# First layer of the next group moved behind the attention of chunks 2 and 3, its operands loaded a group ahead, and a reordered first group

## The chip, the cores and the metric

The kernel runs on one core of a Trainium2 chip. The metric is device time in microseconds of one execution. The time of the kernel before is the median of three runs.

## The reference

There are 64 batch rows `b` of 64 tokens with 512 features. Two residual layers follow each other:

```
w  = L0_weights[itok]                       # one 64x64 matrix per batch row
x1 = x + einsum('bct,bcd->bdt', x, w)       # first layer, mixes the 64 tokens
q, k, v = x1 Wq^T, x1 Wk^T, x1 Wv^T         # 16 heads of 32 features
q = q * min(cond, 4)                        # one factor per batch row
attn = softmax(causal(q k^T / sqrt(32)))    # 64x64 per head and batch row
out = x1 + (attn v) Wo^T
```

All of it is float32.

## The kernel before, in words

**Tiling.** The 64 batch rows are cut into 8 groups (g = 0 to 7) of 8 rows, that is 512 tokens. The feature axis is cut into four chunks of 128 (c = 0 to 3, four heads each), the tokens of a group into four pairs of batch rows (p = 0 to 3). Every float32 product of a projection is made of three matmuls of split operands (a high and a low part, tiles ending in `_h` and `_l`): `product` (L776 to L785) issues 12 matmuls of 512 columns for each filling of a PSUM bank.

**PSUM.** `work` and `av` hold two banks each and `score` four. The first layer (`half_layer`, L742) and the scores (`scores`, L828) of chunks 0 and 1, and of chunks 2 and 3, all write `score`, so each of these three must wait until the one before has been read: the first layer by the copies to SBUF (`x1_copy`, L377, on ScalarE), the scores by the mask additions (`mask_scores`, L556, on VectorE). The attention products (`attend`, L855) write `av`. In the first group the fillings go through four banks by a table written out by hand (`FIRST`, L36), as `av` is free then.

**Order.** Each engine runs a list written by hand. TensorE (`section`, L907), for a group g: q0 k0 q1 k1, attention of chunks 2 and 3 of group g-1, q2, scores of chunks 0 and 1, k2 q3, first layer of group g+1, k3 v0, scores of chunks 2 and 3, v1 v2 v3, the four output projections of group g-1 (L822), attention of chunks 0 and 1 of group g. The first layer waits at L762 (L760 in group 0) until chunks 0 and 1 are masked. VectorE scales the queries (`q_scale`, L548), masks, takes row maxima and sums, transposes in 32x32 blocks (`turn_x1` L534, `turn_prob` L574, `turn_wv` L503), makes the low parts (`x1T_lo` L541, `wv_lo` L509, `attn_lo` L581, `weight_low` L484) and adds the residual (L591). ScalarE copies and takes exponentials (`exp`, L400). GpSimd subtracts the row maxima (`shift`, L320) and multiplies by the reciprocal sums (`normalise`, L325), both on a chunk of 128x1024.

**SyncE's queue** (`section`, L263) issues nearly all transfers in order: once both halves of the first layer of group g are done (`layer_full`), x of group g+1 (`load_x`, L209, four transfers into the single buffer `x_sb`), two of the eight matrices (`load_one_w`, L196, one transfer each into `w_sb`, whose address is read from `idx`), the probabilities of chunks 2 and 3 of group g-1 (`move_prob`, L240, four transfers), the other six matrices, then the 16 transfers that finish the transposition of x1 (`move_x1T`, L228), the probabilities of chunks 0 and 1, and the four stores of group g-1 (`store`, L247). The loop over the groups is a hardware loop here, with addresses from a register.

**Start.** Transfers are issued by SyncE, ScalarE and GpSimd (L252 to L261, L347 to L356, L307). TensorE runs warm-up matmuls on the identity (`warm_up`, L940), transposes the first slice of Wq, runs both halves of the first layer of group 0 and transposes x1 on itself (`transpose_x1_0`, L766). VectorE makes the low part of the first slice of Wq (L701) before it adds the identity to the matrices (`add_eye_0`, L517). ScalarE's first activation comes after its transfers. Wv goes to its transposed place through the tile `x1T`: 32x32 blocks on VectorE, 16 transfers (`move_wv`, L236), then `wv_hi` (L372) and `wv_lo`. In group 0 the transfers of `x1T` for group 1 wait for `wv_low` (L231).

## Time and profile before

| what | value |
|---|---|
| median of three runs | 457.81 us (456.54 to 458.42) |
| the profiled execution | 457.46 us |
| its span, first to last instruction | 455.6 us |
| TensorE busy | 439.2 us, 96% |
| VectorE, ScalarE, GpSimd busy | 286.7, 129.8, 130.4 us |
| mean granted TensorE clock | 0.996 of full |

The profile shows instructions with start and duration in microseconds from the first instruction. Consecutive matmuls overlap, so the cost of a block is read from start to start. A wait in the table of waits is idle time of an engine and the work that ended it. In the rows, PE is TensorE, DVE VectorE, ACT ScalarE, POOL GpSimd; SPq and ACTq are the instruction queues of SyncE and ScalarE as they issue transfers.

### The profile page before, as it was taken

To read this page: it belongs to the slowest core of one execution; us is meant where nothing else is said; L and a number is where in the kernel's file an instruction comes from. 1 tells how busy PE (TensorE), PEld (TensorE's weight loads), DVE (VectorE), ACT (ScalarE), POOL (GpSimd) and SP (SyncE) were. 2 spreads that over 40 slices of the span, in tenths; PEclk is the share of its full clock that TensorE was granted. 3 is DMA by queue.
4 is the path that set the end of the run, shared out by engine and by line. 5 is a ranking of instruction groups with operands and counts; after the bars stand their busy time and mean duration, and the time that the engine had idled before them with its cause. 6 is when DMAs were issued, how large, how long until landed. Compare 5 with 4: busy or idle time off the path is not lost.

```text
span 455.6 us, 13688 instructions
## 1 busy us (share of the span) xinstructions
PE 439.2 (96%) x5876; PEld 349.6 (77%) x5876; DVE 286.7 (63%) x352; ACT 129.8 (28%) x207; POOL 130.4 (29%) x79
## 2 busy tenths in 40 slices
PE   6997999999999999999998999999999999999997
PEld 6783777878777888778886688877888788888885
DVE  2647996577627775296643867367762867447742
ACT  1324461245112341142311532123502423122400
POOL 2102460156003450054300642024600543015600
PEclk9998999999999999999999999999999999999999
DMA  6960254014350244303451044501443034300232
GB/s 182 307 172 15 49 137 102 9 24 109 114 133 9 53 110 151 71 3 76 135 154 25 6 95 131 145 10 43 120 142 79 4 71 129 81 3 1 71 119 92
DMA packets 39961, 39.68 MB, mean 87 GB/s; under 512 B 9090, under 2 KB 25570, under 8 KB 39906
## 3 DMA queue, kind: packets, MB, share of 16 engines
q1 hardware_dynamic: 38626, 37.13, 30.9%
q10 hardware_dynamic: 1088, 1.62, 1.1%
q8 instruction: 46, 0.75, 0.7%
q0 software_dynamic: 192, 0.10, 0.1%
q14 instruction: 9, 0.07, 0.1%
HBM read 13.66 MB, written 8.39 MB: 48 GB/s over the span
## 4 chain that ended last, share of the span: by engine, by line
PE 70%; SPq 11%; DVE 8%; DMA 6%; issue 3%; POOL 1%; ACT 1%; DVEq 0%
PE work L783 41%; PE work L822 18%; PE score L849 4%; SPq L224 4%; PE av L864 4%; DMA beta<-in_cond_dram 2%; SPq L212 2%; PE score L746 2%; DMA probT<-probT 2%; SPq L199 1%; SPq L198 1%; DVE rowmax L566 1%; DVE rowsum L570 1%; DVE prob L559 1%; DVE turned_x L538 1%
## 5 line engine op out<-in xcount | busy, mean ns | idle before, releaser
L322 POOL TENSOR_TENSOR prob<-prob,rowmax 128x1024 f32<-128x1024 f32 x32 | 62.1, 1941 | 253.1 <-DVE rowmax L566 253.1
L327 POOL TENSOR_TENSOR prob<-prob,rowinv 128x1024 f32<-128x1024 f32 x32 | 63.0, 1970 | 35.8 <-DVE rowinv L572 35.7
L359 ACT ACTIVATE KT<-work 128x512 f32<-128x512 f32 x30 | 18.0, 599 | 121.0 <-PE work L783 121.0
L559 DVE TENSOR_TENSOR prob<-score,mask 128x1024 f32<-128x1024 f32 x32 | 38.9, 1218 | 20.8 <-PE score L849 20.8
L570 DVE TENSOR_REDUCE rowsum<-prob 128x16 f32<-128x1024 f32 x32 | 38.6, 1206 | 17.4 <-ACT prob L402 17.4
L783 PE MATMUL work<-x1T_h,wkT_l 128*128 128x512 f32 x120 | 48.4, 404 | 0.0
L783 PE MATMUL work<-x1T_h,wqT_l 128*128 128x512 f32 x116 | 47.1, 406 | 0.9 <-DVE x1T_l L543 0.9
L783 PE MATMUL work<-wvT_h,x1T_l 128*128 128x512 f32 x120 | 47.7, 398 | 0.0
L783 PE MATMUL work<-x1T_h,wkT_h 128*128 128x512 f32 x120 | 46.8, 390 | 0.0
L783 PE MATMUL work<-x1T_l,wkT_h 128*128 128x512 f32 x120 | 46.8, 390 | 0.0
L783 PE MATMUL work<-wvT_h,x1T_h 128*128 128x512 f32 x120 | 46.8, 390 | 0.0
L783 PE MATMUL work<-x1T_l,wqT_h 128*128 128x512 f32 x116 | 45.3, 391 | 1.5 <-issue 1.5
L783 PE MATMUL work<-wvT_l,x1T_h 128*128 128x512 f32 x120 | 46.7, 390 | 0.0
L783 PE MATMUL work<-x1T_h,wqT_h 128*128 128x512 f32 x116 | 45.3, 391 | 0.0
L822 PE MATMUL work<-woT_h,attnT_l 128*128 128x512 f32 x112 | 43.8, 391 | 0.9 <-DVE x L594 0.9
L551 DVE TENSOR_TENSOR QT<-work,beta 128x512 f32<-128x512 f32 x30 | 20.7, 691 | 37.4 <-PE work L783 37.3
L822 PE MATMUL work<-woT_l,attnT_h 128*128 128x512 f32 x112 | 43.6, 389 | 0.0
L822 PE MATMUL work<-woT_h,attnT_h 128*128 128x512 f32 x112 | 43.6, 389 | 0.0
L578 DVE STREAM_TRANSPOSE probT<-prob 128x1024 f32<-128x1024 f32 x32 | 38.6, 1224 | 6.3 <-PE av L864 5.3
L566 DVE TENSOR_REDUCE rowmax<-prob 128x16 f32<-128x1024 f32 x32 | 39.0, 1219 | 1.0
L585 DVE TENSOR_TENSOR attnT_l<-av,attnT_h 128x512 fp32r<-128x512 f32 x28 | 18.0, 683 | 34.0 <-ACT attnT_h L359 34.0
L594 DVE TENSOR_TENSOR x<-work,x 128x512 f32<-128x512 f32 x32 | 21.9, 684 | 25.1 <-PE work L822 25.1
(108 smaller groups left out, 697.8 us busy)
## 6 DMA issues: line engine op xcount, KB each, us to landing
probT<-probT SPq DMA_DIRECT2D x64, 128.0 KB, 2.3
out_dram<-x SPq DMA_DIRECT2D x32, 256.0 KB, 2.0
x_sb<-in_x_dram SPq DMA_DIRECT2D x30, 256.0 KB, 4.2
x1T<-turned_x SPq DMA_DIRECT2D x112, 64.0 KB, 2.0
prob<-in_L_cond_Wk_dram SPq DMA_DIRECT2D x2, 512.0 KB, 8.8
x<-in_L_cond_Wv_dram SPq DMA_DIRECT2D x1, 1024.0 KB, 9.5
x<-in_L_cond_Wo_dram SPq DMA_DIRECT2D x1, 1024.0 KB, 6.1
x1T<-V SPq DMA_DIRECT2D x16, 64.0 KB, 2.0
```

Source lines behind the costliest of these rows:

```text
L224: sp.dma_start(x1T[k * B32:(k + 1) * B32, :, i * P:(i + 1) * P], turned[i * B32:(i + 1) * B32, k:R * C:R, :, :].rearrange("q c p b -> q c ...
L322: nc.gpsimd.tensor_tensor(prob[:, c], prob[:, c], broadcast(rowmax, c), ALU.subtract).then_inc(shifted, 1)
L327: nc.gpsimd.tensor_tensor(prob[:, c], prob[:, c], broadcast(rowinv, c), ALU.mult).then_inc(normed, 1)
L551: nc.vector.tensor_tensor(QT[:, c, :].rearrange("q (b s) -> q b s", b=GB), bank_of(sec, f).rearrange("q (b s) -> q b s", b=GB), beta[:, ba ...
L559: nc.vector.tensor_tensor(prob[:, c].rearrange("q (r p) k -> q r p k", r=R), score[:, :, n * 256:(n + 1) * 256].rearrange("q r (p k) -> q ...
L566: nc.vector.reduce_max(rowmax[:, c, :], prob[:, c], AX_X).then_inc(maxed, 1)
L570: nc.vector.reduce_sum(rowsum[:, c, :], prob[:, c], AX_X).then_inc(summed, 1)
L578: nc.vector.transpose(probT[:, c % 2, 1:3, :].rearrange("q h (s k) -> q h s k", k=B32), prob[:, c].rearrange("q s (h k) -> q h s k", h=2)) ...
L594: nc.vector.tensor_tensor(gens[gen][:, p, :], bank_of(sec, f), gens[gen][:, p, :], ALU.add).then_inc(emptied[sec.bank(f)], 1)
L783: last = nc.tensor.matmul(bank, left[a](c), right[b](c), start=(n == 0), stop=(n == 3 * C - 1))
L822: last = nc.tensor.matmul(bank, a[:, c, p * P:(p + 1) * P], w[:, c, :], start=(c == 0 and a is low), stop=(c == C - 1 and w is wT_h["wo"] ...
L849: last = nc.tensor.matmul(score[b2 * HALF:(b2 + 1) * HALF, r, (c % 2 * PAIRS + p) * S:(c % 2 * PAIRS + p + 1) * S], QT[r * HD:(r + 1) * HD ...
```

## The change

**TensorE, groups 1 to 6:** the first layer of group g+1 stands right behind the attention of chunks 2 and 3 of group g-1; then q2, k2, scores, q3, k3, v0, scores. It now waits for the masks of group g-1, and the scores of chunks 0 and 1 wait for the copies of the first layer. Group 7 has the same order without a first layer.

**Loads:** x and the matrices of group g+2 are issued in section g (group 0 issues those of 1 and 2), between the probabilities of chunks 2 and 3, which go first now, and `move_x1T(g + 1)`. SyncE's loop is unrolled in the program.

**VectorE, ScalarE:** the identity is added, and x1 copied and turned, earlier in the section.

**Group 0:** Wv is moved through `attnT_h` and no longer through `x1T`; `wv_lo` stands behind the turning of x1, and `wv_hi` behind the high part of Wk's third slice; `sum_rows(0, 3)` stands behind `x1T_lo`. `wo3` and `v3` change banks, and attention waits for V pair by pair. The start has fewer warm-ups, another order of its transfers (those of Wq's later slices go from ScalarE's queue to SyncE's, beta goes ahead of the large ones), a small activation that brings the table load ahead of ScalarE's matrix loads, and the first layer's two halves with the transpositions of x1 between them.

```diff
@@ tensor @@
-                    pe.wait_ge(masked, g * C - 2).then_inc(layering, 1)
+                    pe.wait_ge(masked, (g - 1) * C)
...
             def section(sec):
                 attend(g - 1, 1)
-                project_T(sec, "q", 2)
-                scores(sec, 0)
-                project_T(sec, "k", 2)
-                project_T(sec, "q", 3)
                 if not sec.last:
                     first_layer(g + 1)
+                project_T(sec, "q", 2)
+                project_T(sec, "k", 2)
+                scores(sec, 0)
+                project_T(sec, "q", 3)
                 project_T(sec, "k", 3)
...
-            def attend(g, n):
+            def attend(g, n, ready=None):
...
-                for c in (2 * n, 2 * n + 1):
-                    for p in range(PAIRS):
+                for p in range(PAIRS):
+                    if ready is not None:
+                        ready(p)
+                    for c in (2 * n, 2 * n + 1):
...
             def first_section(sec):
-                first_q(sec)
+                first_q(sec, 0)
+                transpose_weight(sec, "wq", 1)
+                first_q(sec, 1)
...
-                pe.wait_ge(emptied[sec.bank("wo2")], sec.filled("wo2"))
-                all_v(sec)
-                attend(0, 0)
+                for f in ("wo2", "wo3"):
+                    pe.wait_ge(emptied[sec.bank(f)], sec.filled(f))
+                attend(0, 0, lambda p: pe.wait_ge(emptied[sec.bank(f"v{p}")], sec.filled(f"v{p}")))
...
-            warm_up(14)
+            warm_up(8)
             first_layer_0(0)
-            first_layer_0(1)
             transpose_x1_0(0)
             transpose_x1_0(1)
-            transpose_weight(section_first, "wq", 1)
+            first_layer_0(1)
@@ sync @@
             def move_x1T(g):
-                if isinstance(g, int) and g == 1:
-                    sp.wait_ge(wv_low, C)
-                else:
+                if not (isinstance(g, int) and g == 1):
                     sp.wait_ge(x1T_low, g * C)
...
             def section(sec, gen):
                 if sec.first:
+                    sp.wait_ge(layer_full, 2)
+                    load_x(1)
+                    load_w(1, W1_SP, [w_loaded] * GB)
                     sp.dma_start(raw["wo"], w_chunks["wo"]).then_inc(raw_loaded["wo"], 16)
                     move_wv()
+                    sp.wait_ge(layer_full, 4)
+                    load_x(2)
+                    load_w(2, range(1), [w_loaded] * GB)
+                    move_x1T(1)
+                    move_prob(0, 0)
+                    load_w(2, range(1, GB), [w_loaded] * GB)
+                    return
+                move_prob(g - 1, 1)
+                if g + 2 < G:
+                    sp.wait_ge(layer_full, 2 * g + 4)
+                    load_x(g + 2)
+                    load_w(g + 2, range(GB), [w_loaded] * GB)
+                if not sec.last:
                     move_x1T(g + 1)
                 move_prob(g, 0)
@@ scalar @@
             act.dma_start(x_sb[HALF:P, 0], x_v[0, 1, :, 0]).then_inc(x0_loaded[0], 16)
+            act.wait_ge(ident_ready, 1)
+            nc.scalar.activation(first_use[:, :], ident[0:1, 0:1], ACT.Copy)
             act.wait_ge(idx_loaded, 16)
-            for b in W0_ACT[:2]:
+            for b in W0_ACT:
                 load_one_w(act, 0, b, w0_loaded[b])
             act.dma_start(x_sb[HALF:P, 1], x_v[0, 1, :, 1]).then_inc(x0_loaded[1], 16)
...
                 attn_hi(g - 1, 3)
+                if not sec.last:
+                    for p in range(PAIRS):
+                        x1_copy(g + 1, (gen + 1) % GENS, p)
                 k_copy(sec, 2)
                 exp(g, 0)
...
+                k_copy(sec, 3)
                 exp(g, 1)
@@ vector, group 0 @@
                 q_scale(sec, 2)
-                wv_lo(0)
-                wv_lo(1)
                 mask_scores(0, 0)
                 mask_scores(0, 1)
                 weight_low(sec, "wk", 2)
                 max_rows(0, 0)
                 q_scale(sec, 3)
                 max_rows(0, 1)
-                wv_lo(2)
-                wv_lo(3)
                 weight_low(sec, "wk", 3)
                 for p in range(PAIRS):
                     turn_x1(1, 1, p)
+                for c in range(C):
+                    wv_lo(c)
                 sum_rows(0, 0)
...
                 weight_low(sec, "wo", 3)
-                sum_rows(0, 3)
                 for c in range(C):
                     x1T_lo(1, c)
+                sum_rows(0, 3)
@@ vector, start @@
-            weight_low(section_first, "wq", 0)
             dve.wait_ge(eye_ready, 2)
             add_eye_0(0)
+            weight_low(section_first, "wq", 0)
             add_eye_0(1)
```

## Rows read from the trace of the kernel before

**Rows 1.** The page, busy time of the engines and their share of the span.

```profile
PE 439.2 (96%) x5876; PEld 349.6 (77%) x5876; DVE 286.7 (63%) x352; ACT 129.8 (28%) x207; POOL 130.4 (29%) x79
```

**Rows 2.** Waits of TensorE: who ended them, us in total, times, longest.

```profile
PE work L783 <- issue: 1.5, 1, 1.5
PE av L864 <- DMA probT<-probT: 1.1, 2, 0.6
...
PE av L864 <- ACT V L359: 0.9, 1, 0.9
PE work L822 <- DVE x L594: 0.9, 1, 0.9
```

**Rows 3.** A stretch: length, busy us (instructions) of each engine, clock, DMA share, GB/s.

```profile
40.80:42.00 1.20, 1.20 (x8) 0.55 (x12) 1.20 (x2) 0.00 (x0) 0.00 (x0) 0.55 0.00 0
```

**Rows 4.** Timeline of group 0, VectorE and GpSimd: start, us, what.

```profile
38.30 2.35 DVE L559 TENSOR_TENSOR prob<-score,mask 128x1024 f32<-128x1024 f32 x2
...
42.46 4.21 POOL L322 TENSOR_TENSOR prob<-prob,rowmax 128x1024 f32<-128x1024 f32 x2 [24.00 <-DVE rowmax L566]
...
44.83 2.39 DVE L511 TENSOR_TENSOR wvT_l<-x1T,wvT_h 128x512 fp32r<-128x512 f32 x1
...
47.74 2.48 DVE L538 STREAM_TRANSPOSE turned_x<-x 128x512 f32<-128x512 f32 x4
```

**Rows 5.** Timeline of the start, several engines.

```profile
5.26 0.77 ACTq L352 DMA_DIRECT2D x_sb<-in_x_dram  x1
...
8.49 1.28 ACT L359 ACT_TABLE_LOAD   x1 [8.49 <-issue]
9.78 0.60 ACT L359 ACTIVATE wqT_h<-work 128x512 fp32r<-128x512 f32 x1
...
11.36 1.95 PE L746 MATMUL score<-x_sb,w_sb 64*64 64x512 f32 x16 [2.09 <-DVE w_sb L521]
...
19.56 0.60 PE L739 MATMUL av<-ident,prob 128*128 128x128 f32 x4
```

**Rows 6.** Line 352, the last quarter of x of group 0: issue to landing.

```profile
DMA to landing us min/median/max: 4.5/4.5/4.5
```

**Rows 7.** Timeline of TensorE and ScalarE in the middle of group 0.

```profile
36.42 2.19 ACT L359 ACTIVATE wvT_h<-x1T 128x512 fp32r<-128x512 f32 x4 [5.98 <-DMA x1T<-V]
...
40.80 3.61 PE L746 MATMUL score<-x_sb,w_sb 64*64 64x512 f32 x16 [3.36 <-DVE prob L559]
```

**Rows 8.** Timeline of VectorE where group 1 begins.

```profile
66.69 4.21 DVE L543 TENSOR_TENSOR x1T_l<-x1T,x1T_h 128x512 fp32r<-128x512 f32 x4
...
73.11 0.65 DVE L551 TENSOR_TENSOR QT<-work,beta 128x512 f32<-128x512 f32 x1
```

**Rows 9.** SyncE's queue (two rows) and ScalarE, groups 0 and 1.

```profile
16.85 4.28 SPq L199 DMA_DIRECT2D w_sb<-in_L_cond_weights_dram  x4
...
97.90 12.52 SPq L224 DMA_DIRECT2D x1T<-turned_x  x16
...
111.86 2.20 ACT L359 ACTIVATE x1T_h<-x1T 128x512 fp32r<-128x512 f32 x4 [0.97 <-DMA x1T<-turned_x]
```

**Rows 10.** The chain that ended last, in groups 6 and 7: start, us, what.

```profile
336.59 11.12 PE work L783 x48
...
349.24 2.94 PE work L783 x12
...
353.78 5.66 PE work L783 x24
359.44 1.88 PE score L746 x16
361.32 5.66 PE work L783 x24
...
389.28 11.12 PE work L783 x48
```

**Rows 11.** Timeline of VectorE in the last group.

```profile
423.75 1.24 DVE L578 STREAM_TRANSPOSE probT<-prob 128x1024 f32<-128x1024 f32 x1
```

More of the change, by code:

```diff
@@ L116, in cond_attention_kernel @@
         idx = sb("idx", [1, B], I32)
+        first_use = sb("first_use", [1, 1])
         beta = sb("beta", [P, B])
@@ L285, in section @@
                         store(sec, g - 1, (gen - 1) % GENS, p)
-                elif not sec.first:
+                else:
                     for p in range(PAIRS):
@@ L291, in _ @@
             section(section_first, 0)
-            with sp.Fori(1, G - GENS, GENS) as g:
-                for i in range(GENS):
-                    section(steady(g + i), (1 + i) % GENS)
+            for g in range(1, G - 1):
+                section(steady(g), g % GENS)
             section(section_last, (G - 1) % GENS)
@@ L646, in section @@
                 attn_lo(g - 1, 1)
+                if not sec.last:
+                    add_eye(g + 1)
                 q_scale(sec, 1)
@@ L649, in section @@
                 attn_lo(g - 1, 3)
+                if not sec.last:
+                    turn_x1(g + 1, (gen + 1) % GENS, 0)
+                    turn_x1(g + 1, (gen + 1) % GENS, 1)
                 q_scale(sec, 2)
+                if not sec.last:
+                    turn_x1(g + 1, (gen + 1) % GENS, 2)
+                    turn_x1(g + 1, (gen + 1) % GENS, 3)
                 mask_scores(g, 0)
@@ L785, in product, with first_q @@
                 last.then_inc(full[sec.bank(f)], 1)
[L787 to L798 removed]
+            def first_q(sec, half):
+                bank = bank_of(sec, "q0")
+                if half == 0:
+                    pe.wait_ge(emptied[sec.bank("q0")], sec.before("q0"))
+                pe.wait_ge(x1T_low, 2 * half + 2)
+                t = slice(half * 256, (half + 1) * 256)
+                for j in range(C):
+                    for w, xT in ((wT_l, x1T_h), (wT_h, x1T_l), (wT_h, x1T_h)):
+                        last = nc.tensor.matmul(bank[:, t], w["wq"][:, j, 0:P], xT[:, j, t],
+                                                start=(j == 0 and w is wT_l),
+                                                stop=(j == C - 1 and w is wT_h and xT is x1T_h))
+                if half == 1:
+                    last.then_inc(full[sec.bank("q0")], 1)
             def project_T(sec, kind, c):
@@ L834, in scores @@
                     pe.wait_ge(emptied[sec.bank(f)], sec.filled(f))
-                if n == 0:
-                    if not sec.first:
-                        pe.wait_ge(masked, g * C)
-                    pe.wait_ge(x1_copied, g * PAIRS + 2)
-                    if sec.first:
-                        pe.wait_ge(x1_0_copied, 2)
-                elif sec.last:
+                if n == 0 and sec.first:
+                    pe.wait_ge(x1_copied, 2)
+                    pe.wait_ge(x1_0_copied, 2)
+                elif n == 0 and sec.last:
+                    pe.wait_ge(masked, g * C)
+                elif n == 0:
+                    pe.wait_ge(x1_copied, g * PAIRS + PAIRS + 2)
+                elif sec.first:
+                    pe.wait_ge(x1_copied, PAIRS + 2)
+                else:
                     pe.wait_ge(masked, g * C + 2)
-                else:
-                    pe.wait_ge(x1_copied, g * PAIRS + PAIRS + 2)
                 for c in (2 * n, 2 * n + 1):
```

83 lines of the change are left out of this document (23 added, 60 removed).

## The prediction

> **What bounds the kernel.** I read four views in order. The page says that TensorE is busy for 439.2 of 455.6 us, 96% [rows 1]: the other engines matter only where TensorE waits for them or for a transfer. The table of waits and the timeline then list what it waits for: 3.36 us before the first layer of group 1 [rows 7], 2.09 us before the one of group 0 [rows 5], 1.5 us with no cause shown, 1.1 us for probabilities, 0.9 us each for V and for a residual [rows 2], and what the slow `x1T_lo` cost q0 of group 1 [rows 8]. The stretches add one loss that no wait shows: after the 3.36 us without work the granted clock is 0.55, the lower level of 1.2 GHz [rows 3]. Last, the chain in group 6, which has no wait: it is TensorE alone, 52.7 us from 336.59 to 389.28 [rows 10]. Such a group can only lose switches between kinds of matmul; the rest is in group 0 and in a few late transfers.
>
> I go through the new order in time, with durations from rows.
>
> **1. The start.** Before, the first layer begins at 11.36 us, right after the identity was added; that stood behind the low part of Wq, this behind ScalarE's high part at 9.78, and this behind the table load at 8.49, which had waited for ScalarE's transfers [rows 5]. Now the table load runs from about 2.1 to 3.4. ScalarE's matrix loads come 0.7 us later and every 1.26 us (I take 4.28 us for four and 0.5 us for the last [rows 9]), so its last quarter of x is issued at about 7.15 instead of 5.26. The first half of the layer can start near 8.5, but the second needs that quarter: 7.15 + 4.5 [rows 5, 6] = 11.65. It ran as the second part of a block from 11.36 to 13.31 and is now at about 11.7. Copies and transpositions of the first half are done by then, so half as much follows it. I step through it: copy 12.9 to 13.4, two transpositions to 14.5, the first half of q0 and Wq's transposition to 16.5, the second half to 18.0, against 19.56 for the end of q0 before [rows 5]. **Gain 1.5** (0 if the transfers land 1.5 us later, 2.5 if ScalarE issues on while the table loads). The table load costs what its row shows, 1.28 us, and the activation follows at once [rows 5].
>
> The Trainium skill (ScalarE: Activation LUTs, What ACT_TABLE_LOAD costs) adds a drain of about 1.4 us to each load. By that, an estimate, the quarter would come 1.4 us later and this gain would be 0.1. The trace has no such gap behind its table load, so the sum goes by the row.
>
> **2. The first layer of group 1** waited for the masks, and these for `wv_lo`, which waited for Wv's copies at 36.42 [rows 4, 7]. Without that the two masks start when the scores end (32.6) and take 2.3 us [rows 4]: done at 34.9. TensorE is ready at 37.3 - 1.5 = 35.7. So the wait goes, with 0.8 us of slack, and the clock stays. Start to start the gap was 40.8 - 37.3 = 3.5 us (the wait of 3.36 is counted from the modelled end of the last matmul), and the layer took 3.5 us instead of 1.9 [rows 7, 10]: **gain 3.5 + 1.7 = 5.2**, and 0.25 us that k3 then waited for Wk's low part at 47.1.
>
> **3. What is late next: Wv.** `wv_lo` now stands behind the turning of x1, and that behind Wk's last low part, which follows the four copies of the layer. Layer half done 36.9, four copies of 0.5 us, high part 39.6, low part 40.2, four turns 2.4 us [rows 4], four `wv_lo` at 0.64 us: 45.2. Two of them had taken 1.6 us on average beside GpSimd, one alone 2.39 [rows 4]; GpSimd, whose two subtractions take 4.21 us [rows 4], is through with its subtractions by 40.5, so I take the short ones. TensorE reaches v0 at 44.1 (k2, k3, one transposition after 37.6). **A new wait of 1.1.** Bounds: 0 if ScalarE is 1 us faster, 2.6 if `wv_hi` (36.42 less 1.5, for 2.2 us) delays the copies by another 1.5.
>
> **4. End of group 0.** V's last copy cost 0.9 us [rows 2]; attention now starts on pairs 0 to 2 without it, but needs the bank of `wo3`, whose low part I put 0.3 us late: **gain 0.55**. SyncE issues x of group 2 and a matrix (37.8 to 41.7) ahead of the 16 x1T transfers, whose blocks are turned only at 42.6: free; those end at 53.1, the probabilities land at 57.5, before attention at 59.5. Then q0 of group 1 lost 1.2 us to `x1T_lo`, slow at 4.21 us for four beside GpSimd [rows 8]. Now GpSimd idles there, as `sum_rows(0, 3)` comes later; the first low part is still 0.7 us late: **gain 0.5**.
>
> **5. The price of that.** `sum_rows(0, 3)`, the normalisation, `turn_prob` of chunks 2 and 3 and the first `q_scale` now follow each other after `x1T_lo`: 63.8, + 1.5, + 2.0, + 1.2 = 68.5, so the scaling ends at 69.15 instead of 73.76 [rows 8]. It gains 4.6 us, TensorE by then about 7, and q1 needs that bank at 67.6. **A new wait of 1.55** (0 to 2.5). Behind it stand only q1 and what follows.
>
> Group 0 and this: 1.5 + 5.2 + 0.25 - 1.1 + 0.55 + 0.5 - 1.55 = **5.3**.
>
> **6. Steady groups.** SyncE sends the probabilities of chunks 2 and 3 first; before, x and two matrices stood ahead. They are turned at about 2.4 us into a section, landed by 7.5, needed at 11.1: the 1.1 us of two waits [rows 2] and a small one go, **gain 1.2**. The first layer needs masks of the group before, long done. Its copies end at about 16 us into the section, the scores that need them start at 20.3; the turns, `add_eye` and `q_scale` fit between. Loads cover: issued from 14.7, needed a section later. The order has one restart less: q2, scores, k2 q3, layer, k3 v0 took 2.94 + 1.60 + 5.66 + 1.88 + 5.66 [rows 10], where a filling right behind another takes 2.72 to 2.81 and one behind something else 2.86 to 2.94. That is 0.2 us a group, **gain 1.3** over seven (0 to 1.3).
>
> **7. SyncE in a section.** After the layer at 14.7: four x transfers 2.7, eight matrices from 18.3 to 27.6, at the pitch of an unrolled stretch, 4.28 us for four [rows 9]; then 16 transfers of x1T, 10.4 us, landing at about 40.5. ScalarE wants them at 42 (its last exponential hangs on v3, which does not move). In group 1 they took 12.52 us, landed 1 us late [rows 9], and cost the 0.9 us at the residual [rows 2]: **gain 0.85**, with 1.5 us of slack.
>
> **8. The last group.** Scores of chunks 0 and 1 come 2.7 us later, which delays the turning of chunk 1, before at 423.75 [rows 11], by 1.1 us; its transfers landed 0.65 us ahead of the attention. **Loss 0.5** (0 to 0.9).
>
> **Sum.** 5.3 + 1.2 + 1.3 + 0.85 - 0.5 = 8.15 us. From the profiled execution, 457.46 us (span 455.6 and 1.86 around it), that gives 449.3 us. It stands 0.35 us under the median of 457.81, which I do not correct for. The 1.5 us without a cause [rows 2] I leave in.
>
> **Rivals.**
> A, the forecast: 449.3 us, **0.60**.
> B, the clock falls at the start. Six warm-ups less, and between 7.4 and 14.5 us TensorE works about half the time; before, it sat idle for 2.09 us in one piece and the layer after it still took 1.95 us [rows 5], but 3.36 us brought the clock down [rows 3]. The gaps now are each under 1.1 us, which speaks against it. If it falls, the layer, the transpositions and much of q0 double: about 2.5 us, 451.8 us, **0.14**. The Trainium skill (TensorE: Matmul & The Clock Gate, Part 1) has the gate follow how busy the array has been recently, which speaks for this case.
> C, the start gains nothing, as ScalarE's loads wait longer behind the table load or land later: 450.8 us, **0.12**.
> D, slower. The x1T transfers end late in every section, because x and eight matrices now stand ahead of them. It decides from a landing at 42 us into the section; at 44 each of six sections loses 0.87 + 1.3 = 2.2 us, 13 us in all: 462 us. For it: SyncE's hiccups, 12.52 us for 16 transfers once. Against it: 1.5 us of slack by pitches of the trace. **0.07**, split 0.04 slower and 0.03 within the bound for a smaller delay.
> E, the change doesn't do what it says in group 0: the masks are still late behind something else and the layer still waits: 5.2 us back, 454.5 us, **0.07**, of which 0.02 within the bound.
>
> **Numbers.** A measurement of this kernel can tell about 0.5%, or 2.3 us, from no change. Faster by more: 0.60 + 0.14 + 0.12 + 0.05 = 0.91; within: 0.03 + 0.02 = 0.05; slower: 0.04. Low end: A with the start at its good bound (1.0), without the first new wait (1.1), with half of the second (0.7) and no loss in the last group (0.5) gives 446.0. High end: A with its waits at their bad bounds (1.5 + 0.95 + 0.4) gives 452.2, and B with the first of them 453.3; I take 453.5. D and most of E stay out.
>
> **What would show it.** No wait of TensorE for `prob` before the second first layer, and that layer in 1.9 us at a clock of 1.00 (step 2); q0 of group 0 ending at 18 (1); waits for `wv_lo` before the first v0 and for the `QT` scaling before q1 of group 1 (3, 5); none for probabilities in groups 1 to 6, perhaps one in group 7 (6, 8); x1T landed before ScalarE's exponentials end (7). The prediction is wrong if a steady group takes over 53 us, or if the layer of group 1 still waits.

## The result, and the profile after

| | before | after |
|---|---|---|
| median | 457.43 us (4 runs, 456.54 to 458.42) | 447.01 us (4 runs, 446.71 to 447.50) |
| the profiled execution | 457.46 us | 446.71 us |
| its span | 455.6 us | 444.9 us |
| mean granted TensorE clock | 0.996 | 1.000 |

The kernel after takes 0.977 of the time before (95% interval 0.975 to 0.980). The forecast was 449.3 us with a range of 446.0 to 453.5: the direction and the range hold, and the forecast is 2.3 us too high.

The page of the kernel after, busy time against [rows 1]:

```profile
PE 432.9 (97%) x5864; PEld 347.7 (78%) x5864; DVE 281.7 (63%) x352; ACT 129.6 (29%) x208; POOL 128.9 (29%) x79
```

TensorE is busy 6.3 us less although it computes the same products. Some 3.7 us of that are in group 0: the six warm-ups fewer (12 records) took 1.9 us, and the layer of group 1, which ran at the lower clock before, took 1.7 us more. Another 2.6 us are in groups 1 to 6, where a switch between kinds of matmul counts as busy. The other 4.4 us of the 10.7 us by which the span shrank are idle time. Its table of waits (us in total, times, longest), against [rows 2]:

```profile
PE work L786 <- DVE QT L554: 1.2, 1, 1.2
PE work L827 <- issue: 1.0, 1, 1.0
PE work L786 <- DVE wvT_l L514: 0.9, 1, 0.9
...
PE av L872 <- DMA probT<-probT: 0.7, 2, 0.4
PE work L786 <- DVE x1T_l L546: 0.6, 1, 0.6
```

No wait of the first layer for `prob` is left, none for V and none for the residual. Behind the start two are new, and both were in the prediction: `wvT_l` before the first V product and the `QT` scaling before q1 of group 1. The two for probabilities are 0.35 us before the attention of group 0 and 0.37 us in the last group.

The cut into stretches puts places on the gain. The columns are length, then busy us of PE, PEld, DVE, ACT and POOL, clock, DMA share and GB/s. The borders are the starts of q0 of group 1 and of group 7, which before stood at 67.89 and 389.21 us:

```profile
0.00:61.60 61.60, 55.48 (x665) 44.46 (x665) 40.36 (x60) 25.46 (x43) 18.68 (x22) 1.00 0.66 169
61.60:377.10 315.50, 314.25 (x4320) 251.63 (x4320) 206.15 (x251) 91.00 (x146) 95.03 (x49) 1.00 0.31 80
377.10:444.90 67.80, 63.14 (x889) 51.56 (x880) 35.18 (x42) 13.12 (x20) 15.20 (x8) 1.00 0.20 60
```

| stretch | before | after | difference |
|---|---|---|---|
| to q0 of group 1 | 67.89 | 61.60 | -6.3 |
| group 1 | 54.80 | 53.94 | -0.9 |
| groups 2, 3, 4, 5, 6 | 53.29, 53.23, 54.44, 52.87, 52.69 | 52.37, 52.20, 52.45, 52.38, 52.18 | -0.9, -1.0, -2.0, -0.5, -0.5 |
| group 7 and the end | 66.4 | 67.8 | +1.4 |

Group 4 holds before's 1.5 us without a cause, and the last stretch after's 1.0: that wait moved, it did not go.

**The start.** The timeline of the kernel after, several engines, against [rows 5], and under it one row of the chain that ended last:

```profile
2.07 1.28 ACT L356 ACT_TABLE_LOAD   x1 [2.07 <-issue]
3.24 0.53 ACTq L198 DMA_DIRECT2D w_sb<-in_L_cond_weights_dram  x1
...
6.17 0.65 ACTq L360 DMA_DIRECT2D x_sb<-in_x_dram  x1
6.70 0.66 SPq L255 DMA_DIRECT2D x_sb<-in_x_dram  x1
...
11.50 1.09 PE L749 MATMUL score<-x_sb,w_sb 64*64 64x512 f32 x8 [0.48 <-DMA x_sb<-in_x_dram]
...
17.53 0.60 PE L742 MATMUL av<-ident,prob 128*128 128x128 f32 x4
```

```profile
6.70 4.66 DMA x_sb<-in_x_dram
```

ScalarE's queue issued its first matrix load at 3.24 us, before its table load had ended at 3.35, and its quarter of x at 6.17, not 7.15. The quarter that counted is SyncE's, issued last at 6.70 and landed 4.66 us later. Group 0 was through with q0 at 17.53 instead of 19.56.

**Group 0 and the beginning of group 1**, TensorE, VectorE, SyncE's queue and ScalarE, against [rows 4, 7, 8, 9]:

```profile
35.39 1.95 PE L749 MATMUL score<-x_sb,w_sb 64*64 64x512 f32 x16
39.20 0.69 DVE L490 TENSOR_TENSOR wkT_l<-work,wkT_h 128x512 fp32r<-128x512 f32 x1 [1.18 <-ACT wkT_h L363]
39.80 2.48 DVE L541 STREAM_TRANSPOSE turned_x<-x 128x512 f32<-128x512 f32 x4
42.21 2.46 DVE L514 TENSOR_TENSOR wvT_l<-attnT_h,wvT_h 128x512 fp32r<-128x512 f32 x4
...
60.76 2.50 DVE L546 TENSOR_TENSOR x1T_l<-x1T,x1T_h 128x512 fp32r<-128x512 f32 x4 [1.55 <-ACT x1T_h L363]
...
67.86 0.65 DVE L554 TENSOR_TENSOR QT<-work,beta 128x512 f32<-128x512 f32 x1
...
90.81 10.96 SPq L225 DMA_DIRECT2D x1T<-turned_x  x16
...
104.79 2.18 ACT L363 ACTIVATE x1T_h<-x1T 128x512 fp32r<-128x512 f32 x4
```

The layer of group 1 has no wait and takes 1.95 us where it took 3.61 [rows 7]. Behind it one can read off the queue on VectorE: low part of Wk, four turnings, four low parts of Wv, the last done at 44.67, and V's first product starts at 44.72. The copy of `x1T` has no bracket, so its transfers had landed.

**A steady group** is still TensorE alone. The chain in group 2 after, against [rows 10]:

```profile
126.71 1.42 PE av L872 x91
128.13 1.88 PE score L749 x16
130.00 5.68 PE work L786 x24
135.69 1.61 PE score L855 x93
137.29 8.41 PE work L786 x36
```

### The profile page after: what moved, and what is told of

Same layout as the page of the kernel before. It is cut to its first block, busy times and chain, and to the rows that moved or that the text cites. A ratio compares the mean times of both kernels' runs of the same rounds, so it can differ in the third digit from the quotient of the medians.

```text
span 444.9 us, 13460 instructions
## 1 busy us (share of the span) xinstructions
PE 432.9 (97%) x5864; PEld 347.7 (78%) x5864; DVE 281.7 (63%) x352; ACT 129.6 (29%) x208; POOL 128.9 (29%) x79
## 4 chain that ended last, share of the span: by engine, by line
PE 80%; DVE 8%; SPq 3%; DMA 3%; issue 2%; POOL 2%; ACT 2%; DVEq 0%; POOLq 0%
PE work L786 48%; PE work L827 19%; PE av L872 5%; PE score L855 5%; PE score L749 3%; SPq L225 2%; POOL prob L332 2%; DVE prob L562 2%; DVE rowmax L569 1%; DMA x_sb<-in_x_dram 1%; DVE probT L581 1%; DVE rowsum L573 1%; DMA attnT_h<-V 1%; ACT x L363 1%; DVE V L509 1%
## 5 line engine op out<-in xcount | busy, mean ns | idle before, releaser
L327 POOL TENSOR_TENSOR prob<-prob,rowmax 128x1024 f32<-128x1024 f32 x32 | 60.9, 1905 | 250.0 <-DVE rowmax L569 250.0
L786 PE MATMUL work<-wvT_h,x1T_l 128*128 128x512 f32 x124 | 49.4, 398 | 0.9 <-DVE wvT_l L514 0.9
L786 PE MATMUL work<-wvT_h,x1T_h 128*128 128x512 f32 x124 | 48.3, 390 | 0.0
L786 PE MATMUL work<-wvT_l,x1T_h 128*128 128x512 f32 x124 | 48.3, 390 | 0.0
L406 ACT ACTIVATE prob<-prob 128x1024 f32<-128x1024 f32 x32 | 33.9, 1058 | 48.9 <-POOL prob L327 48.9
L786 PE MATMUL work<-x1T_h,wkT_l 128*128 128x512 f32 x120 | 46.9, 391 | 0.0
```

Of the source, the lines that this page charges most:

```text
L327: nc.gpsimd.tensor_tensor(prob[:, c], prob[:, c], broadcast(rowmax, c), ALU.subtract).then_inc(shifted, 1)
L406: nc.scalar.activation(prob[:, c], prob[:, c], ACT.Exp, scale=INV_SQRT).then_inc(exped, 1)
L786: last = nc.tensor.matmul(bank, left[a](c), right[b](c), start=(n == 0), stop=(n == 3 * C - 1))
```

## The experiments

Each kernel below is the kernel after with one edit unless it says otherwise. The kernel before was timed in turn with each, and the ratios are to it. Differences to the kernel after are between medians of several executions, or, where it is said, between traces.

**1. wv_first: Wv in its old place.** The first layer of group 1 again waits for masks behind Wv.

```diff
-                weight_high(sec, "wk", 2)
                 for c in range(C):
                     wv_hi(c)
+                weight_high(sec, "wk", 2)
@@ vector @@
                 q_scale(sec, 2)
+                wv_lo(0)
+                wv_lo(1)
                 mask_scores(0, 0)
...
+                wv_lo(2)
+                wv_lo(3)
                 weight_low(sec, "wk", 3)
                 for p in range(PAIRS):
                     turn_x1(1, 1, p)
-                for c in range(C):
-                    wv_lo(c)
```

> The changed kernel with Wv's low parts back where they stood: two of the four ahead of the first masks of group 0, two behind the second row maximum, and the high parts of Wv ahead of the high part of Wk's third slice. Theory (step 2 of the prediction: this order alone made the first layer of group 1 wait): Wv's copies start at 34.55 us as in the changed kernel, so the masks end near 38.0 instead of 35 and the first layer starts at 38.0 instead of 35.39; the low part of Wk's last slice ends near 45, so the first v0 starts near 48.0 instead of 44.72, without a wait of its own. In all +3.2 us, 450.1 us (449.3 to 451.2), a little more if the clock falls to its lower level in the wait. Rival (the order only moved the wait from one place to the other): the 0.9 us before v0 goes and 1.8 us or less remain, 448.5 us or less.

Measured: 451.88 us (451.02 to 452.90), ratio 0.987 (0.983 to 0.991); 4.9 us more than the kernel after. Its waits, and its timeline on VectorE:

```profile
PE score L751 <- DVE prob L562: 3.6, 1, 3.6
PE av L788 <- DVE wkT_l L490: 1.8, 1, 1.8
```

```profile
35.45 1.29 DVE L514 TENSOR_TENSOR wvT_l<-attnT_h,wvT_h 128x512 fp32r<-128x512 f32 x2 [4.27 <-ACT wvT_h L363]
36.66 2.35 DVE L562 TENSOR_TENSOR prob<-score,mask 128x1024 f32<-128x1024 f32 x2
...
42.37 3.21 DVE L514 TENSOR_TENSOR wvT_l<-attnT_h,wvT_h 128x512 fp32r<-128x512 f32 x2
```

VectorE stands idle for 4.27 us in front of the first low part, with the masks queued behind it: the mechanism of step 2 in one bracket. The clock did not follow the wait as it had before. The layer at 39.16 took 1.95 us at a clock of 1.00 right after 3.6 us without work, and only k3, after another 1.8 us, was slow:

```profile
39.10:41.00 1.90, 1.84 (x16) 0.60 (x16) 1.90 (x3) 0.69 (x2) 0.18 (x1) 1.00 0.00 0
46.20:50.80 4.60, 4.55 (x13) 3.50 (x14) 3.74 (x6) 0.00 (x0) 0.74 (x1) 0.63 0.26 67
```

The loss was expected at 3.2 us (451.2 us at most) and came out larger. What follows: the order of Wv on ScalarE and VectorE is worth about half of the whole gain, by the wait and by the clock that follows it. When the clock falls, and on which work, varies; that it falls after idle stretches of this length is seen in both kernels.

**2. start_undone: the old start.** Order of transfers, warm-ups, layer halves and low parts as before, no early activation. Its core:

```diff
-            load_w(0, W0_SP, w0_loaded)
+            load_w(0, W0_SP[:2], w0_loaded)
...
-            act.wait_ge(ident_ready, 1)
-            nc.scalar.activation(first_use[:, :], ident[0:1, 0:1], ACT.Copy)
...
-            warm_up(8)
+            warm_up(14)
             first_layer_0(0)
+            first_layer_0(1)
             transpose_x1_0(0)
             transpose_x1_0(1)
-            first_layer_0(1)
```

> The changed kernel with the start of the kernel before: transfers in their old order and queues, 14 warm-ups, no early activation, both halves of the first layer ahead of the transpositions. Theory (step 1: the start is worth what q0 gains, and all of it reaches the end): q0 of group 0 ends at 19.6 us instead of 17.55, the two later waits of group 0 stay within 0.4 us of 0.9 and 1.25, and the whole is 2.0 to 2.4 us longer: 449.0 us. Rival (what is gained at the start is given back later, as VectorE's chain through group 0 doesn't hang on it): q0 2 us later but the waits before v0 and q1 shorter by 1 us or more, in all under +1.0 us, 447.8 us or less.

Measured: 448.47 us (447.78 to 450.67), ratio 0.979 (0.976 to 0.983): 1.5 us more than the kernel after. q0 of group 0 ended at 19.61 in its trace against 17.53. The wait before v0 (step 3) is 1.32 us instead of 0.88 and the one before q1 of group 1 (step 5) is still 1.25, so nothing downstream took the 2 us of the start: q1 begins at 71.60 against 68.57, 3.0 us later. The medians show only 1.5 us, under the 2.0 to 2.4 expected, and the executions of this kernel spread by 2.9 us: the start is worth 1.5 to 2 us, no closer. The traced execution also shows rival D on a small scale, once, at 217 us. SyncE's queue and ScalarE there:

```profile
199.87 12.44 SPq L225 DMA_DIRECT2D x1T<-turned_x  x16
...
214.16 2.19 ACT L363 ACTIVATE x1T_h<-x1T 128x512 fp32r<-128x512 f32 x4 [1.02 <-DMA x1T<-turned_x]
```

The 16 transfers took 12.44 us (11.42 in the same group of the kernel after), the copy waited, and TensorE lost 0.9 us at the residual: the event of [rows 9], here with the loads in the new order.

**3. order_undone: the old steady order.** The layer behind q3 again, turnings and copies in their old places. The probabilities still go first, and the loads are still made ahead, but between the stores.

```diff
                 attend(g - 1, 1)
-                if not sec.last:
-                    first_layer(g + 1)
                 project_T(sec, "q", 2)
-                project_T(sec, "k", 2)
                 scores(sec, 0)
+                project_T(sec, "k", 2)
                 project_T(sec, "q", 3)
+                if not sec.last:
+                    first_layer(g + 1)
                 project_T(sec, "k", 3)
```

> The changed kernel with the old order of groups 1 to 7 on TensorE, ScalarE and VectorE (q2, scores, k2, q3, first layer, k3), while the probabilities of chunks 2 and 3 still go first on SyncE's queue and x and the matrices are still loaded a group ahead, here between the stores so that they don't delay the x1T transfers. Theory (step 6: one restart of the filling less is worth 0.2 us a group or somewhat more): a group takes 52.7 us from start to start instead of 52.3, in all +2 us (1.2 to 2.8), 448.9 us, and no wait for probabilities comes back. Rival (the order of the matmuls is worth nothing, the gain of the steady groups is the earlier probabilities and nothing else): 446.8 us within 0.4.

Measured: 449.74 us (448.78 to 450.58), ratio 0.983 (0.979 to 0.987). Its chain in group 2:

```profile
127.22 1.41 PE av L877 x90
128.63 2.95 PE work L792 x12
131.58 1.52 PE score L860 x91
133.10 5.67 PE work L792 x24
138.77 1.88 PE score L755 x16
140.65 5.66 PE work L792 x24
```

An attention, five fillings, one scores and the layer take 1.41 + 2.95 + 1.52 + 5.67 + 1.88 + 5.66 = 19.09 us here and 1.42 + 1.88 + 5.68 + 1.61 + 8.41 = 19.00 in the new order. Over a whole group the old order takes 52.57 us in group 2 (new: 52.37), 52.58 in groups 4 and 5 (new: 52.45 and 52.38) and 52.48 in group 6, from 327.52 to 380.00 (new: 52.18). So the old order, with the turnings and copies that went back with it, costs 0.1 to 0.3 us a group, with no probabilities waited for in either. In group 2 only 0.09 of the 0.20 us are in the part that was reordered; 0.1 is in the attention of chunks 0 and 1, 1.51 us against 1.42. The median is 2.7 us above the kernel after, and so is the traced span: these groups, 0.4 us in group 1, and 1.5 us in group 3, where a residual wait of 0.9 us stands as in experiment 2.

**4. loads_in_section: the new order without the loads ahead.** SyncE loads x and the matrices of group g + 1 in section g.

```diff
+                if not sec.last:
+                    sp.wait_ge(layer_full, 2 * g + 2)
+                    load_x(g + 1)
+                    load_w(g + 1, range(2), [w_loaded] * GB)
                 move_prob(g - 1, 1)
-                if g + 2 < G:
-                    sp.wait_ge(layer_full, 2 * g + 4)
-                    load_x(g + 2)
-                    load_w(g + 2, range(GB), [w_loaded] * GB)
+                if not sec.last:
+                    load_w(g + 1, range(2, GB), [w_loaded] * GB)
```

> The changed kernel with x and the matrices of group g+1 issued in section g again (two matrices, then the probabilities of chunks 2 and 3, then six matrices), while the first layer of group g+1 stands behind the attention of chunks 2 and 3. Theory (the earlier place of the layer needs the operands a group ahead): the last matrix lands some 18 us into the section, the layer waits 5 to 7 us for it in each of six groups, and the clock falls to its lower level in each wait and costs 1 to 3 us more: 446.8 + 6 x 8 = 495 us (480 to 505). Rival (the loads had slack of their own and their place is of no matter): within 2 us of 446.8 us.

Measured: 494.37 us (493.12 to 495.77), ratio 1.081 (1.076 to 1.086). Its waits, its timeline in group 2, and the stretch of one layer:

```profile
PE score L747 <- DVE w_sb L530: 33.1, 6, 6.6
```

```profile
142.10 3.69 PE L747 MATMUL score<-x_sb,w_sb 64*64 64x512 f32 x16 [6.60 <-DVE w_sb L530]
```

```profile
142.10:145.80 3.70, 3.70 (x17) 0.88 (x17) 2.58 (x5) 1.09 (x2) 0.00 (x0) 0.50 0.00 0
```

Six waits of 5.5 us on average, and layers of 3.5 to 3.7 us behind them; the one shown ran at a clock of 0.50, the lower level. The new order cannot be had without the loads ahead: they pay for the layer's new place. Whether they earn anything by themselves no run separates.

**5. warm0: no warm-ups ahead of the first layer.**

```diff
             transpose_weight(section_first, "wq", 0)
-            warm_up(8)
             first_layer_0(0)
```

> The changed kernel without the eight warm-ups between the first transposition of Wq and the first layer of group 0, so TensorE idles from 5.4 to about 8.1 us. Rival B of the prediction (few warm-ups let the clock fall at the start): the clock isn't up when the first layer starts, the layer's halves take 1.9 us instead of 1.1 each and q0's matmuls of 256 columns come every 0.24 us instead of 0.12; q0 ends 2 to 5 us later, and the whole takes 449 to 452 us. If so, the eight that are left are what keeps B away. Theory without it (the work between 8 and 14 us is enough by itself): q0 ends within 0.3 us of 17.55, whole 447.0 within 0.6.

Measured: 449.27 us (447.85 to 451.16), ratio 0.981 (0.977 to 0.984). The first half of the layer in its trace:

```profile
8.19 1.98 PE L749 MATMUL score<-x_sb,w_sb 64*64 64x512 f32 x8 [2.75 <-DVE w_sb L524]
```

1.98 us for eight matmuls that take 1.09 in the kernel after; q0 ends at 21.8. The recorded clock of this stretch is 1.00 all the same (from 8 to 10 us), so here it is the durations that show the lower level. Rival B is a real case: the median is 2.3 us above the kernel after, where B was priced at 2.5, and the traced execution, the slowest of the four, 4.2 us. The eight warm-ups that the change kept were enough to avoid it; the six it dropped were not needed.

**6. table_late: no early activation.**

```diff
-            act.wait_ge(ident_ready, 1)
-            nc.scalar.activation(first_use[:, :], ident[0:1, 0:1], ACT.Copy)
             act.wait_ge(idx_loaded, 16)
```

> The changed kernel without the early activation, so the table load stands again right ahead of the high part of Wq's first slice, behind ScalarE's transfers, near 6.9 us. Theory (the chain of identity, low part, high part and table was cut by putting the identity first, and q0 hangs on the last quarter of x): the high part comes at 8.2 instead of 6.88, VectorE's copy of x1 0.5 us later, the second half of the layer waits for x anyway, q0 ends within 0.3 us of 17.55: no change, 447.0 within 0.6. Rival (the early table load is what brought the start forward): q0 ends 1.0 us or more later, 448.0 us or more. Rival by the Trainium skill's drain (the load costs ScalarE 1.4 us more than its row shows, which the changed kernel pays ahead of its transfers): without it the transfers land 1.4 us earlier, q0 ends 0.5 us or more earlier, 446.4 us or less.

Measured: 446.63 us (446.29 to 451.53, 7 runs), ratio 0.976 (0.973 to 0.979): no change. The table is loaded at 7.46 us instead of 2.07, behind the transfers, and the copy follows in time. One execution of the seven, the traced one, took 451.53 us. Its TensorE at the start:

```profile
10.16 1.43 PE L773 MATMUL av<-ident,x 128*128 128x128 f32 x8 [0.72 <-ACT x L361]
...
12.64 1.93 PE L747 MATMUL score<-x_sb,w_sb 64*64 64x512 f32 x8 [1.06 <-DMA x_sb<-in_x_dram]
```

```profile
16.00:20.00 4.00, 4.00 (x23) 4.00 (x21) 1.38 (x2) 1.19 (x2) 1.89 (x4) 0.55 1.07 365
```

The slow stretch begins ahead of the wait of 1.06 us: the eight transpositions at 10.16 already took 1.43 us, where they take 1.09 in the kernel after. The second half of the layer and the work up to 20 us then ran near the lower level, and q0 ended at 21.46 instead of 17.53. Of these 3.9 us 1.1 are a later quarter of x (the layer's second half at 12.64 instead of 11.50), so the clock cost about 2.8 us by the end of q0, near the 2.5 of rival B. The whole execution is 4.9 us longer than the median; the other 1.0 us I did not trace. The five executions of the kernel after in experiment 9 and the four of the result are free of it, so how often it strikes with or without the early activation stays open.

**7. sum3_back: the sum of chunk 3 ahead of the low parts of x1.**

```diff
                 weight_low(sec, "wo", 3)
+                sum_rows(0, 3)
                 for c in range(C):
                     x1T_lo(1, c)
-                sum_rows(0, 3)
```

> The changed kernel with the last row sum of group 0 ahead of the four low parts of x1T again. Theory (steps 4 and 5: that move gains at q0 of group 1 what it loses at q1): GpSimd then normalises beside the low parts, of which one takes 2.4 us; q0 of group 1 takes 4.1 us instead of 2.9, and the wait of 1.25 us before q1 goes; q1 starts within 0.4 us of 68.57: no change, 447.0 within 0.6. Rival (the wait before q1 is a plain loss of the change): q0 as long as now and no wait before q1, 445.8 us.

Measured: 447.29 us (446.80 to 450.11, 8 runs), ratio 0.977 (0.974 to 0.980), the same as the kernel after. The waits show why:

```profile
PE work L786 <- DVE x1T_l L546: 2.2, 2, 1.3
```

```profile
64.12 0.74 PE L786 MATMUL work<-x1T_h,wqT_l 128*128 128x512 f32 x1 [1.27 <-DVE x1T_l L546]
```

The wait for the `QT` scaling before q1 is gone, and q0 waits twice for the slower low parts instead (4.13 us for four beside GpSimd, against 2.50). By the medians, steps 4 and 5 are one trade of about zero. The traced execution, at 450.06 us one of the two slowest of the eight, shows a price that I had not counted: behind the second wait the granted clock was 0.50 from 65 to 67 us, each matmul of q0 took 0.63 us instead of 0.39, and q1 began at 70.61 instead of 68.57. It also has a residual wait of 0.9 us in group 3.

**8. queue_late: rival D forced.** Six more transfers of 32 bytes in each of groups 1 to 6, on SyncE's queue ahead of those of `x1T`. They go to a tile of their own; nothing of the computation changes.

```diff
                 if not sec.last:
+                    for n in range(6):
+                        at = (g * 6 + n) * 8
+                        sp.dma_start(spare[:, at:at + 8], idx[:, 0:8]).then_inc(spare_moved, 16)
                     move_x1T(g + 1)
```

> The changed kernel with six transfers of 32 bytes more on SyncE's queue in each of groups 1 to 6, between the matrices of group g+2 and the x1T transfers of group g+1: rival D, made to happen. They take 0.6 us each, so the x1T transfers land near 44.6 us into a section instead of 41. Theory (step 7: they are wanted at 42): each of the six groups loses 2.0 to 3.5 us at the second output projection or at the next q0, 447 + 6 x 2.7 = 463 us (458 to 469). Rival (VectorE and the banks give more slack than I counted): 450 us or less.

Measured: 455.52 us (454.56 to 457.27, 10 runs), ratio 0.996 (0.994 to 0.998). Its waits, and SyncE's queue, ScalarE and VectorE in group 1:

```profile
PE work L833 <- DVE x L603: 6.7, 5, 2.0
```

```profile
95.51 11.08 SPq L227 DMA_DIRECT2D x1T<-turned_x  x16
...
108.03 2.19 ACT L369 ACTIVATE x1T_h<-x1T 128x512 fp32r<-128x512 f32 x4 [2.98 <-DMA x1T<-turned_x]
...
109.91 1.29 DVE L552 TENSOR_TENSOR x1T_l<-x1T,x1T_h 128x512 fp32r<-128x512 f32 x2
```

The mechanism is there in five groups; group 6 has no loads ahead and is not late. In group 1 the transfers were issued by 106.59 us, 4.8 us later than in the kernel after (101.77), and the copy of `x1T` waited 2.98 us; it started 3.24 us later, so 0.26 of the 4.8 is the group's own shift and about 1.6 us was slack. The price is not what I gave: TensorE waited 0.9 to 2.0 us a group, and the whole is 8.5 us longer, not 16. Coming later, the low parts miss GpSimd's normalisation and two of them take 1.29 us, where two take 2.40 in the kernel after. The slack of this queue is real but small: six more transfers use it up, and most of the gain with it.

**9. after_again: the kernel after, beside the next three.**

> The changed kernel once more, for comparison with the three others of this call on one chip. Theory: 447.0 us within 0.6, the waits before v0 and q1 of group 0 and 1 at 0.9 to 1.3 us each as in its first trace; single executions are up to 4 us longer, where the clock is low at the start or an x1T transfer lands late.

Measured: 446.79 us (446.55 to 447.32), ratio 0.979 (0.976 to 0.981). Attention at 59.59 us, q1 of group 1 at 68.70.

**10. scores_ahead: the second scores of group 0 ahead of v0**, to fill the wait for `wvT_l`.

```diff
                 transpose_weight(sec, "wo", 0)
+                scores(sec, 1)
                 pe.wait_ge(wv_low, C)
                 project_v(sec, 0)
-                scores(sec, 1)
```

> The changed kernel with the scores of chunks 2 and 3 of group 0 ahead of v0 instead of behind it, so that TensorE has work while Wv's low parts are made. Theory (VectorE's chain from Wk's last low part to the low part of wo3 bounds the second half of group 0, not TensorE): the 0.9 to 1.2 us before v0 go, and most of it comes back as a longer wait for the low part of wo3 before the first attention (0.34 to about 1.1 us); 0.1 to 0.4 us gained, 446.8 us. Rival (the wait before v0 is a plain loss of the change, step 3): 0.8 us or more gained.

Measured: 449.07 us (447.36 to 449.85, 6 runs), ratio 0.984 (0.982 to 0.987). The traced execution took 447.36 us:

```profile
PE av L872 <- DVE woT_l L490: 1.2, 1, 1.2
```

The wait for `wvT_l` is gone and a wait of 1.2 us for the low part of Wo stands before the attention, which starts at 60.07 us, 0.5 us later than in experiment 9: no gain. VectorE's chain, not TensorE's order, sets the end of group 0. The median is 2.3 us above that of experiment 9, where 446.8 us was expected: the five other executions took 449.0 to 449.9 us at a mean clock of 0.996. In experiment 7 an execution of that mean clock had its fall at q0 of group 1; whether these did, no trace shows.

**11. scale_ahead: the scaling between the two turnings.**

```diff
                 turn_prob(g - 1, 2)
-                turn_prob(g - 1, 3)
                 q_scale(sec, 0)
+                turn_prob(g - 1, 3)
                 attn_lo(g - 1, 0)
```

> The changed kernel with the first scaling of the queries of each group ahead of the turning of chunk 3 of the group before instead of behind it. Theory (step 5: q1 of group 1 waits only for that scaling, which stands behind a turning that waits for GpSimd): the wait of 1.25 us before q1 goes, q1 starts at 67.3 us, the probabilities of chunk 3 leave 1.2 to 2.3 us later in the steady groups and still land before 11.1 us into the section: 445.8 us. Rival (another wait takes its place: the probabilities of group 0 then land too late for attention at 73 us): 0.4 us or less gained.

Measured: 446.41 us (445.41 to 448.29, 6 runs), ratio 0.979 (0.976 to 0.982). The trace has lost the wait for `QT` and is 1.4 us shorter (span 443.6); the medians differ by 0.4 us, less than the executions spread and no more than the rival had (1.0 was expected). That the wait goes is shown, that it makes the kernel faster by itself is not.

**12. filled: both edits, and VectorE's idle time in group 0 filled.** The turnings of chunks 0 and 1 go between other work, the high part of Wk's last slice ahead of the last copy of x1, and there are eleven warm-ups.

```diff
+                for p in range(PAIRS - 1):
                     x1_copy(1, 1, p)
                 weight_high(sec, "wk", 3)
+                x1_copy(1, 1, PAIRS - 1)
@@ vector @@
-                turn_prob(0, 0)
-                turn_prob(0, 1)
                 mask_scores(0, 2)
+                turn_prob(0, 0)
                 max_rows(0, 2)
+                turn_prob(0, 1)
@@ start @@
-            warm_up(8)
+            warm_up(11)
```

> The changed kernel with both of these edits, and in group 0 the mask of chunk 2 ahead of the two turnings and the row maximum of chunk 2 between them, the high part of Wk's last slice ahead of the last copy of x1, and 11 warm-ups instead of 8 in the gap where TensorE idles from 7.4 to 8.1 us. Theory (VectorE's chain is what bounds group 0: its idle 1.2 us before Wk's last low part and 0.7 us before the second turning are cut): attention of group 0 starts 1.0 to 1.4 us earlier than in the changed kernel, q1 of group 1 2.2 to 2.7 us earlier; 444.6 us. Rival (the gains of group 0 are spent on the transfers of probabilities and x1T, which SyncE issues no earlier): 445.8 us or more.

Measured: 444.82 us (444.37 to 445.46), ratio 0.974 (0.972 to 0.977): 2.0 us under the kernel after on the same chip; all five executions lie under all five of experiment 9. TensorE where group 1 begins:

```profile
58.27 1.55 PE L873 MATMUL av<-probT,V 64*32 64x64 f32 x128 [0.20 <-DMA probT<-probT]
60.15 0.47 PE L787 MATMUL work<-x1T_h,wqT_l 128*128 128x512 f32 x1 [0.32 <-DVE x1T_l L547]
```

The attention starts 1.3 us earlier than in experiment 9, and q1 no longer waits: it begins at 65.67 us, 3.0 us earlier (2.7 at most was expected). This fits a chain on VectorE that binds group 0, but five edits came together, and no run leaves out one of them: how much the scores ahead of v0, the filled idle time, the scaling or the three warm-ups earn is not shown.

## Why the prediction was right, and where its sizes were off

**Step 1, the start: wrong in a premise, size off by 0.5.** I had ScalarE's matrix loads wait for the table load, and took its quarter of x at 7.15 as what binds. The trace has the load at 3.24 within the table load, the quarter at 6.17, and SyncE's quarter as the last. The gain was 2.03 us instead of 1.5; the bound given for a ScalarE that issues on during the load was 2.5. Experiment 6 adds that the early table load is worth nothing that the medians show. What is left is the halves of the layer with the transpositions between them, the place of the identity and the order of the transfers, which no run takes apart. The drain that the Trainium skill (ScalarE: Activation LUTs, What ACT_TABLE_LOAD costs) adds to a table load would, by the prediction's estimate, have left a gain of 0.1. The trace disagrees: the queue went on at 3.24, before the load was over at 3.35, and the activation began at 3.37.

**Step 2, the first layer of group 1: right.** No wait, start at 35.39 (forecast 35.7), clock 1.00, 1.9 us. Experiment 1 brings the wait back with one reordering.

**Step 3, the wait before v0: right.** 0.9 us in the table, 1.12 from start to start, against 1.1; v0 at 44.72 against 45.2.

**Step 4: right in its sizes.** Attention at 59.46 against 59.5, with 0.52 us gained since v0 (forecast 0.55), and 0.6 against 0.5 at q0. One date was too early: the 16 transfers of `x1T` took 12.56 us and were issued by 54.95, so the probabilities were issued up to 57.5, the time when I had them landed, and the attention waited 0.35 us for them. In experiment 9 a wait of the same length is put down to the low part of Wo.

**Step 5, the wait before q1: right, a little smaller.** 1.25 us in the table, 1.41 from start to start, against 1.55; the scaling ended at 68.51, not 69.15. By q1 the kernel is 6.1 us ahead, where the sum of steps 1 to 5 had 5.3.

**Step 6, steady groups: mechanism right, the size short by 1.3 us.** The waits for probabilities are gone in groups 1 to 6, but a group without any wait, as group 6, shrank from 52.69 to 52.18 us, by 0.5 and not by 0.2. Experiment 3 splits that: with the old order and the new loads group 6 takes 52.48, so the order gives 0.3 there (0.1 to 0.2 in groups 2, 4 and 5, which is about what I had) and something else 0.2. The chains put the latter in the switches: the attention of chunks 2 and 3 takes 1.53 us before [rows 10] and 1.41 in experiment 3, and the scores behind q2 1.60 and 1.52. Why they are shorter I did not settle. Between q1 of group 1 and q0 of group 7 the kernel gains 6.0 us; less the 1.5 without a cause and 0.9 of step 7 that is 3.6, where the sum had 2.3 for these groups.

**Step 7: right.** Landed in time, no residual wait; 0.9 us gained. The wait is not excluded, though: it came once each in the traces of experiments 2, 3 and 7, each time in group 3 with transfers that took 12.4 to 12.9 us. Experiment 8 puts the slack at about 1.6 us against my 1.5.

**Step 8: right.** 0.37 us lost against 0.5.

**What I left in.** The wait without a cause was 1.5 us before and is 1.0 after, at another place: 0.5 us that I had not counted.

Beyond the sum, then: 0.8 us by q1, 1.3 in the steady groups and 0.5 of the wait without a cause, together 2.6 us, which is how far the profiled execution lies under the forecast (the last group, 0.4 slower with that wait set apart, matches its 0.5 less one restart within 0.1).

**Rivals.** B happened without warm-ups (experiment 5: 2.3 us by the medians, against my 2.5) and in one execution of experiment 6. C did not occur: q0 ended 2.0 us earlier, and without the new start 1.5 us are lost (experiment 2). D's mechanism exists and sets in close to where I put it, at a lower price (experiment 8). E did not occur; experiment 1 shows what it would have looked like.

## What to carry to other kernels

A wait costs more than its length when the engine behind it has a clock to lose, so look first for the waits after which the same instruction takes longer. To remove one, look at what is queued ahead of the releaser on its own engine, not only at what it computes: here four small low parts and the copies that they wait for, moved behind work that was ready, were half of the gain. And a filler for the engine that waits earns only what the releasing engine's own chain leaves, as experiment 10 shows: price both chains together.

## What the runs showed that I had not expected

- ScalarE's queue issues a transfer (3.24 us) while the engine loads a table (2.07 to 3.35).
- 3.6 us of idle time in experiment 1 left the following layer at full clock, and k3, behind another 1.8 us, fell to the lower level from its fifth matmul on; before, the layer itself ran at the lower level after 3.36 us [rows 3, 7]; in experiment 7 it fell behind waits of 0.93 and 1.27 us; in one execution of experiment 6 the matmuls at the start were slow before the longest gap, 1.06 us. The length of one gap does not say when the clock falls.
- In experiments 5 and 6 matmuls took twice their time at the start (1.98 us for eight instead of 1.09) or half as much again (1.43) in stretches whose recorded clock is 1.00: at the start the durations say more than the clock column.
- One wait of 0.7 to 1.5 us that the profile puts down to nothing stood in 12 of the 14 traces (0.5 and 0.2 us in experiments 2 and 5): in group 4 before, at the last projections after and in eight others, elsewhere in experiments 3 and 12. Its cause stays open.
- The same 16 transfers on SyncE's queue take anything from 10.4 to 12.9 us, in one execution as between them (10.96 to 12.56 in the kernel after). The 10.4 us of step 7 was the lower end.
- A low part of 128x512 takes VectorE 0.63 us with GpSimd idle (2.50 for four, in the kernel after) and more beside its normalisation: 4.13 for four in experiment 7, one of which took 2.39. The Trainium skill (SBUF — State Buffer, SBUF: two separate sides) has VectorE and GpSimd take turns at a shared pair of ports; the rows agree with it.
